# Queries and keys loaded by quarters with padded rows, and an own order of work for the first and last turns

**Profile.** How to read it: one execution, slowest core, us unless ns; L and a number is a source line. 1 busy time by engine, 2 the same in 40 slices (tenths; PEclk the granted TensorE clock), 3 DMA queues, 4 the chain that set the end, 5 groups by cost and what they waited for, 6 DMA issues and landing times.

```text
span 964.9 us, 15818 instructions
## 1 busy us (share of the span) xinstructions
PE 864.0 (90%) x5852; PEld 638.1 (66%) x5852; DVE 554.0 (57%) x1063; ACT 512.3 (53%) x796; POOL 242.5 (25%) x333
## 2 busy tenths in 40 slices
PE   7644375989999999999999999999999999989987
PEld 4103254758786868787777777777777777857675
DVE  1213467467575757575758485857576666655424
ACT  0102442537474757565656666565656575736551
POOL 3003102142322323140505040505050504120210
PEclk9755676889999999999999999999999999999998
DMA  9986861522525161616152625151524243240000
GB/s 349 362 341 223 206 170 23 145 49 78 126 73 132 57 148 45 159 46 152 53 141 64 137 67 137 53 145 47 143 52 145 54 138 67 80 82 2 29 12 12
DMA packets 53068, 109.56 MB, mean 114 GB/s; under 512 B 5280, under 2 KB 14880, under 8 KB 50288
## 3 DMA queue, kind: packets, MB, share of 16 engines
q1 hardware_dynamic: 52992, 108.56, 40.0%
HBM read 74.38 MB, written 33.64 MB: 112 GB/s over the span
## 4 chain that ended last, share of the span: by engine, by line
PE 73%; DVE 8%; issue 7%; DMA 6%; POOL 3%; ACT 1%; SPq 1%; POOLq 0%; DVEq 0%; ACTq 0%
PE bank L503 28%; PE bank L708 12%; PE pair_t L655 5%; PE pair_t L503 5%; PE pair_s L634 5%; PE pair_s L669 4%; DMA hyp<-in_hyper 3%; PE bank L680 3%; PE bank L753 3%; DVE nmax L1128 2%; PE bank L583 2%; PE bank L745 2%; DMA Kp<-qk_scratch 1%; DVE cur L1047 1%; DVE oq L1152 1%
## 5 line engine op out<-in xcount | busy, mean ns | idle before, releaser
L1128 DVE TENSOR_REDUCE nmax<-pair_s 128x4 f32<-128x1024 f32 x128 | 156.2, 1220 | 77.8 <-PE pair_s L634 76.9
L863 ACT ACTIVATE Pr<-pair_t 128x1024 f32<-128x1024 f32 x128 | 131.1, 1024 | 103.7 <-PE pair_t L655 103.5
L708 PE MATMUL bank<-wf,G 128*128 128x256 f32 x512 | 126.1, 390 | 0.0
L503 PE MATMUL bank<-wup_hi,hD_hi 128*128 128x512 f32 x256 | 110.7, 433 | 3.8 <-POOL hD_lo L1323 3.2
L1351 POOL TENSOR_TENSOR x<-x,xcr 128x512 f32<-128x512 f32 x16 | 20.4, 1277 | 355.4 <-DVE x L1186 355.4
L708 PEld LDWEIGHTS bank<-wf,G 128*128 128x128 f32 x512 | 92.3, 190 | 20.0 <-issue 5.4
L503 PE MATMUL bank<-wup_hi,hD_lo 128*128 128x512 f32 x256 | 102.8, 402 | 0.0
L503 PE MATMUL bank<-wup_lo,hD_hi 128*128 128x512 f32 x256 | 102.5, 400 | 0.0
L907 ACT ACTIVATE gl<-bank,rsD 128x512 f32<-128x512 f32 x64 | 43.9, 686 | 79.2 <-PE bank L503 79.0
L634 PE MATMUL pair_s<-Kp,Qp 48*128 48x256 f32 x512 | 66.0, 338 | 16.6 <-DVE nmax L1128 10.4
L634 PEld LDWEIGHTS pair_s<-Kp,Qp 48*128 48x128 f32 x512 | 40.6, 195 | 46.8 <-issue 27.4
(11 more groups left out here) (176 smaller groups left out, 1877.9 us busy)
## 6 DMA issues: line engine op xcount, KB each, us to landing
hyp<-in_hyper SPq DMA_DIRECT2D x16, 1024.0 KB, 10.6
Qp<-qk_scratch SPq DMA_DIRECT2D x32, 384.0 KB, 6.1
Kp<-qk_scratch SPq DMA_DIRECT2D x32, 384.0 KB, 9.0
qk_scratch<-q_hi SPq DMA_DIRECT2D x16, 512.0 KB, 2.8
qk_scratch<-k_hi SPq DMA_DIRECT2D x16, 512.0 KB, 2.8
tC<-rows_scratch SPq DMA_DIRECT2D x16, 384.0 KB, 3.7
cur_scratch<-gen SPq DMA_DIRECT2D x16, 256.0 KB, 10.4
xT_t<-in_xT SPq DMA_DIRECT2D x16, 256.0 KB, 4.1
```

The costliest lines, as they stand in the source:

```text
L503: mm = pe.matmul(dst, l, r, start=first and i == 0, stop=last and i == 2)
L708: mm = pe.matmul(bank[5][:, r * D:(r + 1) * D], G[:, k, r * P:(r + 1) * P], wf2[:, k, :], start=k == 0, stop=k == FT - 1)
L863: act.activation(Pr[:, p % 4, :, :].rearrange("p a n -> p (a n)"), pair_t[:, :, :].rearrange("p a n -> p (a n)"), ACT.Exp, scale=DH ** -0. ...
L1128: dve.tensor_reduce(nmax[:, n % 2, :, p % GP, :], pair_s[:, :, :].rearrange("p a (r n) -> p a r n", r=RT), AX.X, ALU.max, negate=True).the ...
```

**Starting point.**

| | before |
|---|---|
| median of 3 runs | 964.74 us (959.49 to 965.39) |
| profiled execution, its own time | 966.71 us |
| profiled execution, span | 964.9 us |
| TensorE busy | 864.0 us (90%) |
| VectorE / ScalarE / GpSimd busy | 554.0 / 512.3 / 242.5 us |
| mean granted TensorE clock | 0.93 |
| DMA | 109.56 MB, 114 GB/s mean |

**Task.**

```python
# L0, low-rank update with weights made per batch (64 -> 2 x 128 x 256)
down = relu(x @ Wd_b.T + bd);  x = x + down @ Wu_b.T + bu
# L1, layernorm + tanh(cond @ lin_w.T + lin_b), weight and bias
# L2, adaptive attention block
h = layernorm(x) * g1 + b1
q, k, v = split(h @ W_qkv.T + b_qkv)            # 16 heads of 16
attn = softmax(q @ k.T / 4);  o = attn @ v
x = x + (o @ W_o.T + b_o) * a1
h = layernorm(x) * g2 + b2
x = x + (gelu_tanh(h @ W_f1.T + b_f1) @ W_f2.T + b_f2) * a2
# L3, gated block with quantised activations and ternary down weights
h = x * (scale * rsqrt(mean(x * x) + 1e-6));  val, gate = split(h @ up_w.T)
h = val * gelu(gate);  y = act_quant(h) @ weight_quant(down_w).T + x
```

**Modification.**

- The scratch gets a fourth plane, filled once: zeros for queries, ones for keys. Scores of both kinds are now 64 rows deep; the maxima go into rows 3 and 7 of each half instead of rows 48 and 49.
- The order of the columns of the q and k weights changes, so that 32 partitions of the scratch hold one quarter of the head pairs for both halves. Each turn loads queries and keys with eight transfers (four each, 128 partitions of 2 KB) instead of four; a score waits for its own quarter alone.
- The lists of the first five turns (0 to 4) and the last five (14 to 18) are written out in one sequence, in which an operation may stand before or after those of another turn. Loading, splitting and rounding of the shared weights become items in these lists. The list of the repeating turns is a new one too.

```diff
-KQ = 3 * DH
-KM = KQ + 2
+KR = 4 * DH
...
+            sp.wait_ge(zero, 6)
+            sp.dma_start(qk_scratch[0, :, 3, :], ys[:, :, :].rearrange("p r n -> p (r n)")).then_inc(planes_out, 16)
+            sp.dma_start(qk_scratch[1, :, 3, :], Kp[:, 1, 0:2, :].rearrange("p c n -> p (c n)").bitcast(F32)).then_inc(planes_out, 16)
...
-            def load_heads(dst, w, par, arrived):
-
-                for half in range(2):
-                    sp.dma_start(dst[64 * half:64 * half + KQ, par, :, :].rearrange("p (j c) n -> p j (c n)", j=4).bitcast(F32),
-                                 qk_scratch[w, 64 * half:64 * half + 64].rearrange("(j d) r n -> (d r) j n", j=4)).then_inc(arrived, 16)
+            def load_heads(dst, w, j, par):
+
+                sp.dma_start(dst[:, par, 2 * j:2 * j + 2, :].rearrange("p c n -> p (c n)").bitcast(F32),
+                             qk_scratch[w, 32 * j:32 * j + 32].rearrange("a r n -> (a r) n")).then_inc(heads_in[j], 16)
...
                 def b_s(p):
+                    if p % 2 == 0:
+                        pe.wait_ge(heads_in[p // 2], 32 * b + 32)
                     if p == 0:
-                        pe.wait_ge(qp_in, 32 * b + 32)
-                        pe.wait_ge(kp_in, 32 * b + 32)
...
-            turns(pe, turn, "PE", {(0, ("A", "q", 0)): with_qkv, (2, None): with_f1, (3, None): with_up})
+            turns(turn, "PE")
...
-            turns(dve, turn, "DVE", {(0, ("A", "ln", 0)): qkv_weights, (1, ("B", "o", 3)): late_weights, (2, ("B", "o", 3)): ternary})
+            turns(turn, "DVE")
```

The lists of TensorE for the first turns, cut ("W" items are the shared weights, a number with a colon is the turn that the next items belong to):

```diff
-        A.down A.up A.ht A.q A.k A.v
...
-        A.down A.up B.s0 B.s1 B.s2 A.ht B.s3 B.m0 B.s4 A.q B.s5 B.t0 A.k B.s6 B.t1 B.s7 B.t2 B.m1 B.t3 B.o0 B.t4 B.o1 B.t5 A.v B.t6 B.o2 B.t7 B.o3
...
-        A.down C.proj B.s0 A.up B.s1 B.s2 C.ht B.s3 C.f0 B.m0 C.f1 B.s4 C.f2 C.f3 B.s5 A.ht B.s6 B.t0 B.s7 A.q B.t1 B.m1 A.k B.t2 A.v B.o0 ...
+        0: A.down A.up W.qkv A.ht A.q A.k A.v 1: A.down A.up B.s0 B.s1 B.s2 B.s3 A.ht B.m0 B.s4 B.s5 B.t0 B.s6 B.t1 B.s7 B.t2 A.q B.m1 A.k B.t3 B.o0
+        B.t4 B.o1 B.t5 A.v B.t6 2: A.down 1: B.t7 B.o2 B.o3 2: A.up C.proj B.s0 B.s1 C.ht B.s2 W.fa W.abs B.s3 C.f0 B.m0 C.f1 B.s4 A.ht C.f2 B.s5 C.f3
+        B.t0 B.s6 A.q B.s7 B.t1 A.k B.m1 B.t2 B.o0 A.v B.t3 C.g0 B.t4 C.g1 B.t5 B.o1 B.t6 C.g2 B.t7 C.g3 B.o2 B.o3 3: A.down 2: C.xt 3: B.s0 C.proj
+        W.up B.s1 A.up D.u0 ...
```

The list of the DMA queue for a repeating turn:

```diff
-        C.tc A.load B.m0 A.qs B.m1 A.ks D.y0 A.ql A.kl D.y1
+            C.tc A.load B.m0 B.m1 A.qs A.ks A.ql0 A.ql1 A.kl0 A.ql2 A.kl1 A.kl2 D.y0 A.ql3 D.y1 A.kl3
```

**Outcome.** Faster: a run takes 3.0% less time than it did.

The changed kernel takes 934.72 us (median of 4 runs, 933.57 to 935.74) against 962.13 us before (median of 4, 959.49 to 965.39): ratio 0.9698, 95% interval 0.9671 to 0.9724. For the kernel before, a fourth run of 959.52 us has joined the three whose median was 964.74 us. The profiled execution spans 933.9 us, with a mean granted clock of 0.946 (before 964.9 us and 0.93). The two profiled executions are 31.0 us apart and the medians 27.4: the one of the kernel before was among its longer ones, so some 4 us of the lead in the two traces are not in the medians.

A forecast was written before the change was run, and what follows sets the result against it. The prediction took TensorE to bound the kernel, but not everywhere, with room in the head. It took 17 us from the head and 3 us from the tail: 965 - 17 - 3 = 945 us, range 930 to 959.

The forecast's parts named there:

- TensorE bounds the middle, so at most 4 us can be won there: Repeating turns, 241 to 850 us: TensorE busy 605.3 of 609 us, so reordering or splitting transfers gives back about 4 us at most.
- No cost for 64 rows instead of 48: Score matmuls: keys and queries 64 rows deep instead of 48 or 50 add no cost, as existing depths take 283 and 280 ns.
- Five microseconds from the first quarter of the keys: Head: the first score waits for one quarter of the keys instead of all of them, counted as 5 us.
- Four microseconds for the shared weights, moved away from the starts of turns: Head: the weights' sum and the shared weights' splits and rounding leave the turn starts, counted as 4 us.
- Five microseconds from the wait for a batch's low-rank weights: Head, two waits of 9.6 us: some 5 us less, since the next batch may start before the turn ahead ends.
- Three microseconds from work that leaves the stretch with the low clock: Head, 72 to 241 us, mean granted clock 0.76: work moving out of the low-clock stretch gives another 3 us.
- The tail, 3 us: 850 to 965 us: of 16.8 us idle time, mostly the last batch's serial chain, 3 us counted as gain.
- The strongest way to the other side: Turns 3 to 15: late last quarters cost TensorE 2.5 us a turn, adding 33 us; time ends near 978 us.

**Why the time ended where it did, and the prediction beside it.**

Sixteen batches pass through four stages (A: low-rank update, norms, queries, keys, values; B: attention; C: projection and MLP; D: gated block), and in each of 19 turns every engine works through a fixed list of operations for up to four batches. The shared weights are those that all batches use; they are split, summed and rounded once.

**The main cause.** The gain of 27.4 us (962.13 to 934.72 us) comes from two parts that only pay together: the new order of the operations, and queries and keys that are loaded and waited for by quarters. The new loads alone, under the old lists, gave nothing (962.38 against 962.57 us, ratio 0.9998). The new lists alone, with the old whole loads, took 970.41 us, 7.8 us more than the kernel before. Both together take 934.72 us. With loads and layout in place, undoing one part of the lists costs: 14.3 us with the shared weights split, summed and rounded at their old places (949.02 us); 10.4 us with every operation kept in its own turn (945.12 us). The new list for the nine repeating turns is worth 9.4 us over the old lists with the same layout (952.96 against 962.38 us); 6.0 us of it are the nine shorter turns, and in the two traces another 2.9 us lie in the last turns, where the lists are the same and the granted clock is 1.00 instead of 0.93. These sizes overlap in the head and need not add up.

**TensorE bounds the middle, so at most 4 us can be won there (and the sum counted none): this step failed.** The prediction took busy time at full clock as fixed and counted only the idle rest. The turns became 0.67 us shorter (seven turns took 348.62 us before and 343.95 after) with no less idle time: the busy time of the same matmuls fell from 346.47 to 341.49 us. With the new list in the middle turns alone they were 49.14 us long, with the old list under the new layout 49.81 us, so it is the order: nine turns of 0.67 us are 6.0 us. The starts of the matmuls show where. Over seven turns the time from one start to the next sums to 70.9 us before and 65.3 us after where the next matmul is of another kind (328 and 307 places), and to 277.2 and 278.5 us where it is of the same kind. The two runs that differ in this list alone show the same: 71.4 us at 329 places with the old list and 65.2 us at 307 with the new one. A change of kind costs time here: within the second projection of the MLP the next matmul starts after a median of 216 ns, and from there to a score after 309 ns. No run moved one such pair by itself.

**No cost for 64 rows instead of 48: right.** The score matmuls have a median of 285 ns at 64 rows and 283 at 48. The Trainium skill, in "TensorE: Matmul & The Clock Gate", section "Step-by-step: what each phase is for", says of the weight load that its time scales with the columns and that the row count does not matter; the trace agrees: the weight loads of the scores have a median of 186 ns at 48 rows and at 64.

**Five microseconds from the first quarter of the keys: right at its place, wrong as a term.** The first score of the first batch was to wait for a quarter of the keys instead of all. It started at 105.64 us instead of 111.80. Under the old lists that start came early too, at 105.28 us, and the time did not move, since VectorE had two steps of the norm ahead of the first maximum and the second score then waited 4.28 us for it. Under the new lists the quarters are worth much more than 5 us: with the four transfers of the queries issued together, those of the keys likewise, and all eight waited for, the kernel took 956.51 us, 21.8 us more (issue order and waiting together, between runs of different sets), with waits of 7.6, 6.0, 4.1 and 3.3 us at the first scores of turns 1 to 4. A further 13.9 us (970.41 us; 11.7 counted against each run's own set) went with the old form of the loads, 48 partitions per half in two transfers: a transfer of the keys lands after a median of 8.0 us in that run, a quarter after 4.4 us with all waited for and after 3.6 us in the changed kernel. The Trainium skill, in "DMA: Bandwidth & Descriptors", says under "Overlap DMA with compute" in its rules for kernel authors to issue early and wait late; the waits here agree: 4.8 us in all when each score waits for its own quarter, 21.1 us when the first score of a turn waits for everything. The same rules say that two transfers to disjoint partition halves serialize and one transfer over 128 partitions should take their place; no run here shows that part by itself, since the form changed together with the padding.

**Four microseconds for the shared weights, moved away from the starts of turns: mis-sized.** They are worth 14.3 us (949.02 us with them put back). The prediction priced the wait for the sum of the down weights (4.0 us) and overlooked that ScalarE's split of the f1 and up weights stood ahead of turn 1's stage A: the kernel before waits 4.2 us there, and put back the split makes TensorE wait 4.5 us, beside 5.8 us for the sum and 3.9 us for the rounded weights.

**Five microseconds from the wait for a batch's low-rank weights: this step failed.** The long one of the two waits, 8.5 us, is the very first operation of turn 0, behind the prologue, where no list can change anything: the weights of the first batch are made ahead of the lists. It is 8.9 us in the changed kernel, so at most the other wait, 1.1 us, was to be had. What freedom to leave the turn gives lies elsewhere, at the scores of turn 2: with every operation kept in its own turn, TensorE waits 7.4 us for a maximum there instead of 2.8, and the time is 10.4 us longer.

**Three microseconds from work that leaves the stretch with the low clock: right in kind, too small in these traces.** Between the projections of batches 0 and 1 the same work (280 and 277 recorded matmuls) takes 42.1 us of busy time at a mean clock of 0.85 before, and 38.6 us at 0.89 after: 3.6 of the 8.8 us won there are busy time. The next stretch, to the projection of batch 2, gives 2.5 us more (52.4 us of busy time at 0.94, 49.9 at 1.00). A part of both is the new order; it is not separated from the clock.

**The tail, 3 us: the size came, the reason did not.** The prediction wanted it from the tail's idle time, which fell only from 16.8 to 16.3 us. From the projection of batch 12 to the end the kernel before takes 207.9 us and the changed kernel 204.7. The run with the new list in the repeating turns and the old lists for the last ones takes 204.6 us, and three others with the new last lists and a clock of 1.00 between the projections of batches 14 and 15 take 203.1 to 204.3 us, so the new lists of the last turns give 1.5 us at most. The rest goes with the clock: between those two projections it is 0.93 before (48.94 us), 1.00 with the old last lists in that run (46.05 us), and 0.96 in the changed kernel (46.35 us). Both traces with the old repeating list have 0.93 there and all six with the new one 0.96 or more, each a single execution; why is open.

**The strongest way to the other side did not happen.** Last quarters that come late were to cost 2.5 us in each turn. The changed kernel waits 4.8 us for keys in the whole run.

The range, 930 to 959 us, held 934.72 us, but partly by luck. The forecast gain was 20 us (965 to 945) and the measured one 27.4: the term for the low-rank weights was wrong, the one for the shared weights less than a third of its size, the ceiling on the middle was too low, and the interaction of loads and lists, the largest effect of all, had no term.

**What to carry to other kernels.**

An engine that is 99% busy can still get faster by order alone: compare the busy time of the same work, not only the idle time, and count where it changes from one kind of operation to another. When a change has a part that makes data come earlier and a part that uses the earlier arrival, price neither by itself: here the first gave 0 us and the second cost 8 us, and both gave 27. Work done once in the ramp of a pipeline (splitting, summing, rounding of shared weights) belongs into gaps of every engine in its way, also those that only feed the one that is waiting; and before a wait is credited to a change, look at whether the operation that waits lies where the change can act.

**What the runs showed that I had not expected.**

- The clock differed in the tail for the same work: 302 matmuls of one turn with identical lists took 48.94 us at a mean granted clock of 0.93 in one trace and 46.05 us at 1.00 in another. In the first, TensorE had been idle 1.42 us ahead of a score at 858.08 us, and over the 8 us from there its clock was 0.57; the second has the same gap (1.41 us at 851.39 us) and 1.00 behind it. So these gaps do not tell the two apart; what does is open.
- With the fuller head the granted clock was higher: in the stretch from 72 to 241 us it was 0.76 before (117.6 us busy) and 0.84 after (129.9 us), and from 162 to 241 us it is 1.00 in the changed kernel and 0.88 in the kernel before, with 0.62 as late as 204 to 210 us.
- Scores of 48 and 64 rows cost alike (283 and 285 ns), so the padding cost TensorE nothing, while bytes moved rose from 109.56 to 118.48 MB and the share of DMA time fell from 40.0% to 36.6%: a third more bytes for the loads of queries and keys, in less DMA time over the kernel.
